# A mixture-of-experts kernel: a different start of the weights load, and different steps for the splits of its quarters

### Which function is being tuned?

```python
x = x + 0.5 * ffn(layernorm(x), Wg, W_in, W_out)
x = x + attn(layernorm(x), key_param_tokens, value_param_tokens)
x = x + 0.5 * ffn(layernorm(x), Wg, W_in, W_out)

# ffn: 8 experts, the best 2 of each token, at most C = 1280 slots in an expert
inp = buf[:, :C]                                  # (E, C, 256), tokens put into slots
a, g = split(einsum('ech,ehf->ecf', inp, W_in))   # W_in (E, 256, 1024)
out_e = einsum('ecf,efh->ech', gelu(a) * g, W_out)  # W_out (E, 512, 256)
y = (gathered * gates).sum(axis=1)                # both choices of a token
```

### What was edited?

SyncE no longer starts the load when the fourth quarter is split, but when the sums of the second chunk of the new expert have landed (`sum_loaded` of q = 6 in the first half of the loop, of q = 11, the second chunk of the next turn, in the second half). The load of the second expert of a layer, ahead of the loop, starts as before. The quarters were split in the first step of chunks 1, 2, 3 and 4 of an expert; now they are split at the steps (2, 0), (3, 0), (3, 2) and (4, 0), written (chunk, step).

```diff
--- before.py
+++ after.py
@@ -41,6 +41,7 @@
 WIN = KT * 2 * F
 WCOLS = WIN + FT * D
 PIECES = 4
+PIECE_AT = {(2, 0): 0, (3, 0): 1, (3, 2): 2, (4, 0): 3}
 WP = WCOLS // PIECES
 S = 1024
 ST = S // P
@@ -247,7 +248,8 @@
                 with sp.Fori(0, NPAIR - 1) as i:
                     for b in range(2):
 
-                        sp.wait_ge(w_split, i * (2 * PIECES) + PIECES * (layer * E + b + 2))
+                        q = (b + 1) * CPE + 1
+                        sp.wait_ge(sum_loaded[q % 2], i * (32 * PAIR // 2) + 32 * (layer * LAYER_CHUNKS // 2 + q // 2 + 1))
                         load_weights(i * 2 + (b + 2))
 
             def store_gates(layer):
@@ -802,10 +804,10 @@
                     if ft == 1 and not (last and q + 1 == PAIR):
                         slots_hi(i, q + 1)
                     b = q // CPE
-                    if ft == 0 and q % CPE and not (last and b == 1):
+                    if (q % CPE, ft) in PIECE_AT and not (last and b >= 1):
 
                         act_e.wait_ge(w_loaded, i * 64 + 32 * (layer * E + b + 2))
-                        weights_hi(1 - b, q % CPE - 1)
+                        weights_hi(1 - b, PIECE_AT[q % CPE, ft])
 
                 gate_exps(layer)
                 slots_hi(0, 0)
@@ -1043,9 +1045,9 @@
                     nc.vector.tensor_tensor(xT[:, q % 2, LO, :, 0:SW], TP[:].rearrange("p (k n) -> p k n", k=KT),
                                             xT[:, q % 2, HI, :, 0:SW].bitcast(F32), ALU.subtract).then_inc(xT_ready, 1)
 
-                def split_weights(i, q):
-
-                    b, m = 1 - q // CPE, q % CPE - 1
+                def split_weights(i, q, m):
+
+                    b = 1 - q // CPE
                     cols = slice(m * WP, (m + 1) * WP)
                     dve.wait_ge(w_hi, i * 2 * PIECES + (PIECES * (layer * E + q // CPE + 1) + m + 1))
                     nc.vector.tensor_tensor(w_hl[:, b, LO, cols], w_raw[:, cols], w_hl[:, b, HI, cols].bitcast(F32),
@@ -1077,8 +1079,8 @@
                                             ALU.subtract).then_inc(hid_ready, 1)
                     if ft == 1 and not (last and q + 1 == PAIR):
                         slots_lo(i, q + 1)
-                    if ft == 0 and q % CPE and not (last and q >= CPE):
-                        split_weights(i, q)
+                    if (q % CPE, ft) in PIECE_AT and not (last and q >= CPE):
+                        split_weights(i, q, PIECE_AT[q % CPE, ft])
                     if ft == 3:
                         pick_gates(i, q)
```

### Where does the old version spend its time?

One profiled execution on the slowest core, in us unless ns is written; L12 is line 12 of the kernel. 1 busy time (PEld: TensorE's weight loads), 2 busy tenths in 40 slices (PEclk: granted clock), 3 DMA queues, 4 the chain that ended last, 5 costly groups with the idle time before them and its releaser, 6 DMA issues.

```text
span 1155.3 us, 22620 instructions
## 1 busy us (share of the span) xinstructions
PE 1029.2 (89%) x7922; PEld 993.8 (86%) x7922; DVE 795.7 (69%) x2384; ACT 417.0 (36%) x842; POOL 694.5 (60%) x728
## 2 busy tenths in 40 slices
PE   4754999899999999969999999349999999999996
PEld 3653999899999999858999998339999999899996
DVE  4987767677777777635566665567677776777764
ACT  3532323222222222147777776232222222222221
POOL 3435667667676677525445444367676776676764
PEclk9955999999999999979999999559999999999999
DMA  9522333342333422160111111133343324422320
GB/s 326 179 62 83 62 127 87 120 127 73 117 114 94 127 79 79 56 201 20 37 38 37 38 37 56 37 93 62 121 125 93 95 82 132 134 75 87 90 62 9
DMA packets 68591, 106.10 MB, mean 92 GB/s; under 512 B 20884, under 2 KB 51608, under 8 KB 68448
## 3 DMA queue, kind: packets, MB, share of 16 engines
q0 software_dynamic: 23680, 56.62, 16.8%
q1 hardware_dynamic: 44832, 48.44, 13.4%
HBM read 81.98 MB, written 37.95 MB: 104 GB/s over the span
## 4 chain that ended last, share of the span: by engine, by line
PE 71%; issue 9%; DVE 8%; POOL 6%; DMA 3%; ACT 2%; POOLq 0%; SPq 0%; DVEq 0%
PE bank L593 35%; PE bank L606 18%; PE bank L683 7%; PE bank L694 5%; PE bank L575 3%; POOL oh_code L348 2%; POOL w_hl L356 1%; PE bank L538 1%; DVE stats L904 1%; POOL token_sums L403 1%; DMA token_sums<-io,cur_out 1%; PE bank L530 1%; DMA io<-token_sums,cur_out 1%; DVE io L1091 1%; ACT xn L756 1%
## 5 line engine op out<-in xcount | busy, mean ns | idle before, releaser
L593 PE MATMUL bank<-xT,w_hl 128*128 128x256 f32 x3840 | 525.3, 287 | 4.8 <-DVE xT L1043 2.8
L593 PEld LDWEIGHTS bank<-xT,w_hl 128*128 128x128 f32 x3840 | 488.8, 194 | 5.8 <-DVE xT L1043 3.6
L801 ACT ACTIVATE act<-bank 128x256 f32<-128x256 f32 x320 | 122.9, 384 | 546.6 <-PE bank L593 544.8
L606 PE MATMUL bank<-w_hl,m_ring 128*128 128x256 f32 x1920 | 284.4, 284 | 13.4 <-DVE m_ring L1076 13.3
L606 PEld LDWEIGHTS bank<-w_hl,m_ring 128*128 128x128 f32 x1920 | 253.6, 192 | 16.3 <-DVE m_ring L1076 14.2
L1072 DVE TENSOR_TENSOR act<-act,bank 128x256 f32<-128x256 f32 x320 | 133.6, 417 | 135.0 <-ACT act L801 134.8
L378 POOL DMA_INDIRECT rows<-normed_tokens,cur_in x160 | 161.9, 1012 | 71.4 <-issue 33.6
L1076 DVE TENSOR_TENSOR m_ring<-act,m_ring 128x256 fp32r<-128x256 f32 x320 | 137.0, 428 | 10.9
L505 POOL TENSOR_TENSOR sqsum<-sqsum,sq 128x512 f32<-128x512 f32 x56 | 72.6, 1297 | 92.0 <-ACT sq L871 91.8
L394 POOL DMA_INDIRECT io<-token_sums,cur_out x80 | 84.8, 1060 | 47.9 <-DMA token_sums<-io,cur_out 24.9
L394 POOL DMA_INDIRECT io<-out_x,cur_out x80 | 84.8, 1060 | 46.8 <-DMA out_x<-io,cur_out 23.8
(11 more groups left out here) (132 smaller groups left out, 1030.6 us busy)
## 6 DMA issues: line engine op xcount, KB each, us to landing
w_raw<-in_L_ffn_W_in SPq DMA_DIRECT2D x16, 1024.0 KB, 5.4
normed_tokens<-xn SPq DMA_DIRECT2D x16, 516.0 KB, 4.2
w_raw<-in_L_ffn_W_out SPq DMA_DIRECT2D x16, 512.0 KB, 7.0
x<-in_L_attn_inputs SPq DMA_DIRECT2D x8, 512.0 KB, 7.6
out_x<-x SPq DMA_DIRECT2D x8, 512.0 KB, 2.9
x<-token_sums SPq DMA_DIRECT2D x7, 512.0 KB, 7.3
rows<-normed_tokens,cur_in POOLq DMA_INDIRECT x160, 3.6
io<-token_sums,cur_out POOLq DMA_INDIRECT x80
```

Of the source, the lines that this page charges most:

```text
L593: mm = nc.tensor.matmul(bank[s % 4][:, half * SW:(half + 1) * SW], w_in_hl[:, (q // CPE) % 2, a, kt, f0:f0 + P], xT[:, q % 2, c, kt, 0:SW] ...
L606: mm = nc.tensor.matmul(bank[4 + q % 2][:, sl * D:(sl + 1) * D], m_ring[:, s % 4, a, sl * P:(sl + 1) * P], w_out_hl[:, q // CPE, c, ft, :] ...
L801: nc.scalar.activation(m_act[:, s % 4, :], bank[s % 4][:, 0:SW], ACT.Gelu).then_inc(gelu_done, 1)
```

### What were the times without the change?

| what | value |
|---|---|
| time, median of three (lowest, highest) | 1160.0 us (1154.06, 1160.05) |
| the profiled execution: its time, its span | 1157.04 us, 1155.3 us |
| granted TensorE clock, mean over the span | 0.939 of full speed |
| PE busy (share of the span) | 1029.2 us (89%) |
| DVE, ACT, POOL busy | 795.7, 417.0, 694.5 us |
| first product on PE, L593, 3840 matmuls | 525.3 us busy, 4.8 us idle before |
| second product on PE, L606, 1920 matmuls | 284.4 us busy, 13.4 us idle before |
| product, high and low part of the hidden values on DVE, L1072, L1074, L1076 | mean 417, 321, 428 ns |
| high part of a quarter on ACT, L783; low part on DVE, L1051 | median 825, 951 ns |

### What was expected?

The prediction took TensorE to bound the expert stages. Stalls at twelve loads, 6 x 4.5 + 6 x 2.5 = 42 us, less 10 us recovered, made the kernel 32 us slower: 1192 us, range 1166 to 1212.

### Faster or slower?

Run time went up by 5.3%.

The changed kernel takes 1220.5 us (median; 1217.9 to 1221.9) against 1159.9 us of the kernel before, measured again beside it: ratio 1.053, 95% interval 1.050 to 1.057, about 60 us slower. The profiled execution has a span of 1219.1 us, 63.8 us more than before, at a mean granted clock of 0.919 (before 0.939).

A forecast was written before the change was run, and what follows sets the result against it.

The forecast's parts named there:

- TensorE bounds these stages: Expert stages: TensorE works almost without a gap; its waits for hidden values, 13.3 us, are nearly all the change can remove.
- some 10 would be won: Expert changes: moving the weight load away from the scatters of sums recovers about 10 us of TensorE's waits.
- ScalarE would stand about 8 us: Step (2, 0): the first quarter is due at 179.78 us, weights land about 187.8, so ScalarE stands 8 us.
- 3.4 us of slack at TensorE: After step (2, 0): TensorE's lead of two steps absorbs 3.4 us of ScalarE's wait, leaving some 4.5 us of stall.
- twelve standings would add up to 42 us: Twelve loads, six in each layer, wait this way: 6 x 4.5 + 6 x 2.5 = 42 us.
- only 2.5 us each: At the three loop turns of each layer TensorE loses time anyway, so stall there was put at 2.5 us.
- 27 were forecast: The six places away from loop turns: some 4.5 us of stall each, 27 us in all.
- let the load start earlier: Expert's second chunk: freed of GpSimd's 2.99 us scatter wait, the load's start at 183.2 us becomes 180.2, hardly earlier.
- 42 us, less 10, is 32 us slower: Whole kernel: 42 us of stalls less 10 us recovered gives 32 us slower, 1192 us; slower by over 0.5% had chance 0.82.
- The strongest way to the other side: Gathers and uncontended load land several us earlier, slack absorbs the wait, 10 us remain: 1150 us; faster by over 0.5%, chance 0.10.

### Why the prediction named the right cause and half the size

The main cause of the 60 us is that the first split of the next weights, at step (2, 0), the first of the expert's third chunk, now comes some 8 us before the load that it needs has landed. ScalarE waits 93.1 us for weights in all (before 1.5), 91.1 of it there, TensorE stands 54.8 us for hidden values (before 13.3) and, after standing, runs at half its clock for some microseconds, which makes the same matmuls 18.8 us longer. Putting the splits later, with the load still late, gave 1154.9 us; putting the load back, with the splits where the change has them, gave 1159.7 us. The kernel before took 1157.9 us beside both, so either takes away the whole loss.

Point by point:

- That TensorE bounds these stages and that of its 13.3 us of waits some 10 would be won, by taking the load away from the scatters of sums: the amount came out, the reason did not. Of the 54.8 us, ten places where the weights were awaited make 52.0 us, so the other waits shrank from 13.3 to 2.8. But the load delays the scatters at its new place too. At all ten places GpSimd's wait for a scatter, 1.5 to 3.0 us, ends while TensorE stands for the weights anyway, and no other wait of TensorE for hidden values follows in that chunk. With the load still late and the splits put later, TensorE stood only once for the weights, 0.5 us; GpSimd's waits for scatters then came to 47.6 us (before 48.7), TensorE's waits for hidden values to 12.7, and the time was only 3 us below that of the kernel before. That the 10 us came out is luck in part.
- That ScalarE would stand about 8 us, with 3.4 us of slack at TensorE: right. Most of the waits were 6.9 to 9.0 us, and the slack can be read from any of them: 8.31 us of ScalarE's waiting became 4.82 us of standing, 11.01 became 7.51, so 3.5 us.
- That twelve standings would add up to 42 us: too small, 52.0. The prediction gave the six at turns of the loop only 2.5 us each, because TensorE loses time at the turns anyway. In the kernel before, the waits of TensorE show such a loss at one turn only (2.0 us). In the changed kernel two of the six turns, both in the first layer, lose time to the loop (1.83 and 2.34 us); behind them ScalarE's wait was 1.58 and 2.62 us and TensorE did not stand for the weights at all. At the other four TensorE stood 4.4 to 4.9 us. The six places away from the turns make 33.4 us, where 27 were forecast; most of the difference is at the first place of each layer, 7.51 and 7.07 us. There the prediction let the load start earlier, freed of the wait at the expert change, but left step (2, 0) where it was; in the first layer this step, too, came 2 us earlier (177.7 instead of 179.8 us), while the load could not start before 181.0.
- The step that failed is the sum, "42 us, less 10, is 32 us slower", which let TensorE go on at full speed after each standing. It did not: PE busy rose by 18.8 us for the same matmuls. At the first standing the granted clock is 1.00 before it and 0.50 for 6 us behind it. With 4.27 us of extra matmuls in the standing TensorE kept 1.00 in six of eight such places, beside the same loads. Not all of the 18.8 us lies behind the ten standings: behind the two turns that lost time to the loop, the 12 us read 0.86.

The sum with the measured terms: 52.0 us of standing, less 10.5, and 18.8 for the clock, and 2.7 more at the loop turns (4.7 us where 2.0 were), is 63.0 us; the span grew by 63.8.

The strongest way to the other side, that the load would land early enough for the slack, did not come about: GpSimd has two gathers of rows and four of sums to issue behind the last scatter, one after another, and they leave the load no earlier start. At the place read above it landed 7.1 us after its start.

### What carries over to other kernels?

Before a transfer is tied to a later event, set three times side by side: when that event comes, how long the transfer lands after it, and when the first reader is due; the lead of the bounding engine must cover the difference, and the reader may be moved as well as the start. Where the bounding engine is TensorE, a standing is to be priced twice, once for the time and once for the half clock behind it: here 52.0 us of standing came with 18.8 us of slower matmuls. A wait that is removed makes the next deadline come earlier, too. And a transfer that is moved takes its collisions along: the scatters beside the load landed late at its new place as at its old one.

### What did the runs show of the hardware that was not expected?

The length of a standing alone did not decide whether the clock fell. With 24 extra matmuls of 256 columns put ahead of eight of the waits, TensorE still stood 1.87 us at one of them, and the six matmuls behind took 1.64 us, so the clock had fallen. With 18 of 512 columns in their place, it stood 2.68 us at a place that had no extra work; the six behind took 0.98 us, and the 12 us behind read a granted clock of 1.00. In the kernel before, too, the clock fell behind some of its short waits: 0.86 over the 12 us behind a wait of 1.92 us, 1.00 behind one of 1.93 us. Why was not settled.
